# Layer 0 attention of a fused two-layer AdaLN transformer on 8 cores: column-tiled products in two groups a head pair instead of four

## The chip, the cores and the metric

One Trainium2 chip, all 8 cores (two dies of four), each running the same program on its own data. The time is device time in microseconds of the slowest core. Before the change it is 594.3 us, the median of 3 runs (593.84 to 595.72).

## What is computed

Two layers on x of 16 batches x 512 tokens x 128. Layer 0, cut to what matters here:

```python
h = _layernorm(x) * (1 + ca) + sa
q, k, v = (h @ W).reshape(b, n, 8, 64).transpose(0, 2, 1, 3)      # for Wq, Wk, Wv
attn = softmax(einsum('bhid,bhjd->bhij', q, k) * 64 ** -0.5)
x = x + ga * (einsum('bhij,bhjd->bhid', attn, v).reshape(b, n, 512) @ Wout + bout)
h = _layernorm(x) * (1 + cb) + sb
x = x + gb * ffn0(h)            # 8 experts by argmax of h @ w_gate, at most 100 tokens each, counted over all batches in order
```

Layer 1 is an attention of 16 heads with a relative bias and a mixture of 8 experts, on the same x. A core answers for 2 of the 16 batches. Of the others it needs only how many tokens chose each expert, as far as these counts are not yet full.

## The kernel before

**What runs.** The program is written by hand for the five engines. `path_steps(total)` makes one list of steps `(batch, (kind, ...))`, and each engine walks through this list and does its part of each step; semaphores tie the parts together. So the list is the order of work of every engine at once. Two lists are built: `SHORT`, of 4 batches (two early ones whose tokens are counted, then the core's own two), and `LONG`. After the first three batches a flag tells whether the counts are full, and then the short list goes on. The profiled executions run the short one: batches 0 and 1 are early (`ph.prefix`), 2 and 3 own.

**A head pair.** Layer 0 has 4 pairs of heads a batch. A pair p has these kinds of steps, with their engines:
- `proj0` p: queries and keys of the pair, 6 products of the full array (128 x 128 weights); ScalarE copies the high part (`hi0_up`), VectorE takes the low part (`lo0_up`).
- `max0` p, i for i 0 to 3: scores of the high parts alone, 2 products of 64 rows each that run side by side in the array (row-tiled); VectorE reduces them to negated row maxima, line 1068.
- `mt0` p: the maxima transposed, 4 transposes of the full array into bank Y; ScalarE copies them to `mrow`, line 857.
- `sc0` p, jc for jc 0 to 3: transposed scores of 128 keys, 3 x 2 row-tiled products and 2 that add `mrow`; ScalarE takes the exponential into `Pt[:, jc]`, line 867.
- `sum0` p, jc for jc 1 to 3: GpSimd adds `Pt` blocks into `PS`, lines 743 and 747.
- `pv0` p, jc: two column-tiled products V x Pt (128 x 64 weights, one head in each half of the columns) that add up over jc in bank O; after jc 3 ScalarE copies O out (`oc0_up`).
- `z0` p: two column-tiled products of ones x PS, the sums of the softmax, into bank Y; then `zt` (VectorE: transpose, reciprocal; ScalarE: spread the reciprocals, line 887) and `rz0` (VectorE: transpose, scale the pair's output, line 1088).

Scores, maxima, projections and values use a ring of three PSUM units of two banks in turn (`ring`, `NU = 3`). Products wait in `claim()` until the reader of the unit's last use is done: for maxima VectorE, for scores ScalarE, for a projection VectorE's low part. Bank Y (`side`) is one more such unit, for `mt0`, `z0`, `gates`, `out0`, `count`, `full`, `pos` and `ht` of layer 0 (the set `SIDE`).

**The order.** The loop at the end of `path_steps` goes over batches and pairs. For jc 0 to 3 it places `sc0` p, jc, then `pv0` one block behind: `pv0` of the pair before, 3, after the first scores, and `pv0` p, jc - 1 after the others. `max0` of the next pair follow in twos at jc 1 and 2, `z0` of the pair before at jc 1, `mt0` of the next pair, `zt` and `proj0` two pairs ahead at jc 3. `after0` and `before0` put the batch-wide pieces at places (p, jc) of a pair: `out0` (output product), `ln`, `lnb`, `ht` (layer norm: statistics, normed tile, its transposes) and `count` or `gate0` of the batch before, and `load`, `ln`, `lnb`, `scb`, `ht`, `gates`, `xp` of the batch after. `full`, the product behind the flag, follows at (3, 0).

**The gates.** `gates_step` on VectorE (line 1020) makes the gates in three operations from bank Y. The last one raises `gates_up`, and that is also what the next use of bank Y waits for (`freed_by`).

## Time and profile before

| | |
|---|---|
| median of 3 runs | 594.3 us |
| the profiled execution | 596.3 us |
| its span on the slowest core (core 2) | 594.6 us; the eight cores 588.8 to 594.6 |
| busy, share of that span | TensorE 558.0 us (94%), its weight loads 351.4 (59%), VectorE 375.1 (63%), ScalarE 337.0 (57%), GpSimd 268.9 (45%) |
| column-tiled O<-Pt,V of both layers, line 1322 | 105.2 us |
| row-tiled ring<-qk of layer 0 | 84.1 us |
| row maxima of layer 0, VectorE, line 1068 | 64 of 1,220 ns |
| exponential of layer 0, ScalarE, line 867 | 64 of 1,022 ns |
| sums over Pt, GpSimd, lines 747 and 743 | 32 of 2,387 ns, 16 of 2,405 ns |

Layer 0's loop over pairs runs from about 28 us (batch 0, pair 0) to 260 us. All TensorE products have one source line, 1322 (a helper), so they are told apart by the tiles they write and read and by their shapes. "128*64" is a product with 128 rows and 64 columns of weights (column-tiled), "64*128" a row-tiled one. A 32-bit product stands as two records, so the two products of one `pv0` or `z0` are "x4". TensorE's records overlap, since products are pipelined: what one costs is the distance of starts, not its length. A row's bracket gives the idle time before it and who ended it.

### The profile page before, as it was taken

The page shows a single profiled execution, that of the slowest core. Times are in us where ns is not written, and L with a number is a line of the kernel's source. Part 1 is how long each engine was busy: PE and PEld are TensorE (multiplying, and loading weights), DVE is VectorE, ACT ScalarE, POOL GpSimd, SP SyncE. Part 2 cuts the span into 40 slices and gives each one's busy share as a digit, 9 for nine tenths or more (in the row PEclk, how much of TensorE's full clock was granted, in tenths as well). Part 3 has the DMA queues.
Part 4 walks back from the last instruction along what each step waited for, and adds up shares of the span by engine and source line. Part 5 has one row for each costly group of instructions (what it writes and reads, how often), then busy time and mean ns, then how long its engine had stood idle before and what let it go on. Part 6 is the DMA issues. An engine that isn't in the chain of part 4 may idle for free.

```text
span 594.6 us, 8727 instructions; the slowest of 8 cores (588.8 to 594.6 us)
## 1 busy us (share of the span) xinstructions
PE 558.0 (94%) x3164; PEld 351.4 (59%) x3164; DVE 375.1 (63%) x683; ACT 337.0 (57%) x508; POOL 268.9 (45%) x224
## 2 busy tenths in 40 slices
PE   7899999999999999899988999999999989999994
PEld 6544455545554556444455445366767767888884
DVE  4557856785678555858676775875643376755554
ACT  4356664676466555445546556756566655555651
POOL 3146643664456445455222012405234445566663
PEclk9899999999999999889999899999999997999998
DMA  7207650000000000000000000000000000000000
GB/s 175 77 0 191 202 142 1 1 2 17 2 2 0 1 1 0 2 0 2 2 0 1 2 0 1 2 0 1 1 1 2 1 1 0 15 5 1 1 1 24
DMA packets 11169, 13.04 MB, mean 22 GB/s; under 512 B 1360, under 2 KB 8944, under 8 KB 11120
## 3 DMA queue, kind: packets, MB, share of 16 engines
q1 hardware_dynamic: 11120, 12.41, 7.8%
q8 instruction: 28, 0.46, 0.3%
q14 instruction: 21, 0.17, 0.1%
HBM read 11.86 MB, written 0.55 MB: 21 GB/s over the span
## 4 chain that ended last, share of the span: by engine, by line
PE 64%; DVE 18%; issue 8%; ACT 6%; POOL 2%; DMA 1%; SPq 0%; POOLq 0%; ACTq 0%; DVEq 0%
PE ring L1322 38%; PE O L1322 13%; PE Y L1322 9%; DVE nm L1195 3%; DVE nm L1068 3%; PE Y L1418 2%; DMA Pt<-wqkv 1%; ACT nrm L839 1%; DVE st L1040 1%; DVE th L1270 1%; ACT th L961 1%; DVE acc L1292 1%; POOL rstd L733 1%; PE ring L1592 1%; ACT Pt L930 1%
## 5 line engine op out<-in xcount | busy, mean ns | idle before, releaser
L799 POOL TENSOR_TENSOR hs<-hs,th 128x512 f32<-128x512 f32 x64 | 93.3, 1459 | 100.2 <-DVE th L1270 100.1
L1322 PE MATMUL O<-Pt,V 128*64 128x512 f32 (+1 forms) x512 | 105.2, 621 | 0.0
L867 ACT ACTIVATE Pt<-ring 128x1024 f32<-128x1024 f32 x64 | 65.4, 1022 | 60.5 <-PE ring L1322 59.1
L1322 PE MATMUL ring<-hT,w 128*128 128x512 f32 (+1 forms) x336 | 93.9, 415 | 2.3 <-DVE w L1002 1.0
L1270 DVE SCALAR_TENSOR_TENSOR th<-th,ring 128x512 f32<-128x512 f32 x64 | 44.0, 687 | 80.6 <-ACT th L961 80.4
L1068 DVE TENSOR_REDUCE nm<-ring 128x2 f32<-128x1024 f32 x64 | 75.2, 1220 | 28.4 <-PE ring L1322 28.2
L930 ACT ACTIVATE Pt<-ring 128x1024 f32<-128x1024 f32 x64 | 65.1, 1023 | 41.3 <-PE ring L1322 41.0
L1322 PE MATMUL ring<-qk 64*128 64x512 f32 x512 | 84.1, 438 | 4.4 <-DVE nm L1068 2.0
L1195 DVE TENSOR_REDUCE nm<-ring 128x2 f32<-128x1024 f32 x64 | 76.1, 1221 | 18.5 <-PE ring L1322 18.2
L747 POOL TENSOR_TENSOR PS<-PS,Pt 128x1024 f32<-128x1024 f32 x32 | 76.4, 2387 | 16.4 <-ACT Pt L867 15.7
L1322 PEld LDWEIGHTS ring<-qk 64*128 64x128 f32 x512 | 44.7, 190 | 51.7 <-issue 24.6
L958 ACT ACTIVATE hs<-ring 128x512 f32<-128x512 f32 x64 | 38.2, 596 | 64.5 <-PE ring L1322 64.5
L1322 PEld LDWEIGHTS ring<-hT,w 128*128 128x128 f32 (+1 forms) x336 | 59.1, 189 | 14.6 <-DVE w L1002 1.3
L743 POOL TENSOR_TENSOR PS<-Pt 128x1024 f32<-128x1024 f32 x16 | 38.5, 2405 | 42.2 <-PE Y L1322 32.7
L1322 PE MATMUL ring<-fT,w 128*128 128x512 f32 x192 | 54.0, 418 | 1.2 <-DVE w L1264 1.1
L1322 PEld LDWEIGHTS Y<-wd,hs 128*128 128x128 f32 x352 | 46.4, 194 | 9.1 <-issue 3.9
L1322 PE MATMUL Y<-wd,hs 128*128 128x128 f32 x352 | 47.6, 279 | 3.2 <-DVE acc L1292 2.0
L1322 PE MATMUL ring<-qk,xs 96*128 96x512 f32 x128 | 42.7, 425 | 5.7 <-DVE nm L1195 4.5
L1322 PE MATMUL ring<-xs,qk 128*128 128x512 f32 x128 | 45.5, 437 | 1.7 <-ACT xs L920 0.8
L733 POOL TENSOR_TENSOR rstd<-ve,neghalf 128x4 f32<-128x4 f32 x14 | 14.2, 1018 | 68.5 <-DVE ve L1049 68.5
L1322 PEld LDWEIGHTS ring<-fT,w 128*128 128x128 f32 x192 | 35.1, 194 | 16.4 <-issue 5.8
L1062 DVE TENSOR_TENSOR qk<-ring,qk 128x1024 fp32r<-128x1024 f32 x16 | 19.6, 1225 | 38.1 <-ACT qk L853 38.1
(191 smaller groups left out, 740.0 us busy)
## 6 DMA issues: line engine op xcount, KB each, us to landing
wgu<-wgu SPq DMA_DIRECT2D x8, 512.0 KB, 10.8
wd<-wd SPq DMA_DIRECT2D x8, 256.0 KB, 11.6
biasd<-tabx SPq DMA_DIRECT2D x1, 2048.0 KB, 12.6
xin<-x SPq DMA_DIRECT2D x4, 256.0 KB, 3.1
Pt<-wqkv SPq DMA_DIRECT2D x1, 768.0 KB, 8.2
Pt<-wmod SPq DMA_DIRECT2D x2, 256.0 KB, 4.9
out<-acc SPq DMA_DIRECT2D x4, 128.0 KB, 1.8
wgate<-wmod SPq DMA_DIRECT2D x2, 128.0 KB, 7.2
```

Of the source, the lines that this page charges most:

```text
L733: pool.tensor_tensor(rstd[:, :], ve[:, :], neghalf[:, :], ALU.pow).then_inc(pool_a.sem, pool_a.add())
L743: pool.tensor_tensor(PS[:, :, :], Pt[:, 0, :, :], Pt[:, 1, :, :], ALU.add).then_inc(ps0_up.sem, 1)
L747: pool.tensor_tensor(PS[:, :, :], PS[:, :, :], Pt[:, jc, :, :], ALU.add).then_inc(ps0_up.sem, 1)
L799: pool.tensor_tensor(hs[:, turn(ph, n), :], hs[:, turn(ph, n), :], th[:, n % 2, :], ALU.mult).then_inc(hs_up.sem, 1)
L867: act.activation(Pt[:, jc, :, :], unit(ph, "sc0", p, jc)[:, :, :], EXP, scale=SCALE0).then_inc(p0_up.sem, 1)
L930: act.activation(Pt[:, n % 4, :, :], unit(ph, "sc1", g, jc, hp)[:, :, :], EXP, scale=SCALE1).then_inc(p1_up.sem, 1)
L958: act.activation(hs[:, turn(ph, n), :], unit(ph, "gu", n)[:, 1, :], COPY, scale=0.5)
L1062: dve.tensor_tensor(qk[:, i, 1, :, :], unit(ph, "proj0", p)[:, :, :], as32(qk[:, i, 0, :, :]), ALU.subtract).then_inc(lo0_up.sem, 1)
L1068: dve.tensor_reduce(nm0[:, k, 0:65:64], unit(ph, "max0", p, k)[:, :, :], X, ALU.max, negate=True).then_inc(max0_up.sem, 1)
L1195: dve.tensor_reduce(nm1[:, g % 2, 2 * half:2 * half + 2, h], unit(ph, "max1", g, k)[:, :, :], X, ALU.max, negate=True).then_inc(max1_up.se ...
L1270: dve.scalar_tensor_tensor(th[:, n % 2, :], th[:, n % 2, :], 1.0, unit(ph, "gu", n)[:, 0, :], ALU.add, ALU.mult).then_inc(gs_up.sem, 1)
L1322: return pe.matmul(o, lhsT, rhs, start=start, stop=stop, **k)
```

## The change

It rewrites the order of steps for all batches but the last (`pair`, in place of the loop's body), and one release.
- `pv0` stands in two groups of two a pair: blocks 2 and 3 of the pair before, with `z0` behind them, after the first scores; blocks 0 and 1 of the pair itself after its third scores and the next pair's maxima.
- `max0` of the next pair come after the first scores' group, after the second scores, and two after the third scores.
- `v0` (values, full array) stand between and after the last maxima of pair 0. `zt` stands after the maxima, and the scaling `rz0` ahead of the projection instead of after it and all else of the pair. The spreading of the reciprocals has a step of its own, `rzb`.
- `ht` come after the second group, `out0` ahead of the first, `gates` after the second group of pair 3, `count` after the maxima of pair 2, `full` after the first scores of pair 3, now of batch 2 as before but with another piece ahead of it on bank Y. `load` moves from pair 1 to pair 0.
- Bank Y is released from the gates by VectorE's second operation, the last that reads it (`gread_up`), no longer by the third.

```diff
--- before.py
+++ after.py
@@ -59,6 +59,60 @@
             return [(k + 1, ("max0", 0, i)) for i in range(4)], (k + 1, ("mt0", 0))
         return [(first, ("max1", 0, i)) for i in range(8)], (first, ("mt1", 0))
 
+    def pair(k, p):
+
+        maxima, turned = ahead(k, p)
+        prev = (k, p - 1) if p else (k - 1, PAIRS - 1)
+
+        def beside(spot):
+            if k:
+                for s in {(1, "sc0"): [("out0",), ("ln", 1)], (1, "max1"): [("lnb", 1)], (1, "pv"): [("ht", 1)],
+                          (2, "max3"): [("count",)],
+                          (3, "sc0"): [("full",)] if k == EARLY else []}.get((p, spot), ()):
+                    add(k - 1, *s)
+            for s in {(0, "sc0"): [("load",)], (1, "end"): [("ln", 0)], (2, "sc0"): [("scb",)],
+                      (2, "max1"): [("lnb", 0)], (2, "pv"): [("ht", 0)], (3, "pv"): [("gates",)],
+                      (3, "end"): [("xp",)]}.get((p, spot), ()):
+                add(k + 1, *s)
+
+        add(k, "sc0", p, 0)
+        beside("sc0")
+        if k == 0 and p in (1, 2):
+            add(0, "init", 2 + p)
+        if prev[0] >= 0:
+            add(prev[0], "pv0", prev[1], 2)
+            add(prev[0], "pv0", prev[1], 3)
+            add(prev[0], "z0", prev[1])
+        if 0 < PAIRS * k + p <= E1:
+            add(k, "expert", PAIRS * k + p - 1)
+        steps.append(maxima[0])
+        add(k, "sc0", p, 1)
+        add(k, "sum0", p, 1)
+        steps.append(maxima[1])
+        beside("max1")
+        add(k, "sc0", p, 2)
+        add(k, "sum0", p, 2)
+        steps.append(maxima[2])
+        if p == 0 and k:
+            add(k, "v0", 0)
+        steps.append(maxima[3])
+        beside("max3")
+        if prev[0] >= 0:
+            add(prev[0], "zt", prev[1])
+        if p == 0 and k:
+            add(k, "v0", 1)
+        add(k, "pv0", p, 0)
+        add(k, "pv0", p, 1)
+        beside("pv")
+        add(k, "sc0", p, 3)
+        add(k, "sum0", p, 3)
+        steps.append(turned)
+        if prev[0] >= 0:
+            add(prev[0], "rzb", prev[1])
+            add(prev[0], "rz0", prev[1])
+        project(k, p)
+        beside("end")
+
     def project(k, p):
 
         k, p = k + (p + 2) // PAIRS, (p + 2) % PAIRS
@@ -66,16 +120,8 @@
 
     def after0(k, at):
 
-        chosen = [("gate0",)] if k >= first else [("count",)]
-        between = {(1, 0): [("out0",), ("ln", 1)], (1, 1): [("lnb", 1)], (1, 2): [("ht", 1)], (1, 3): chosen,
-                   (2, 0): [("pos",)] if k >= first else [], (3, 0): [("full",)] if k == EARLY - 1 else []}
-        for s in between.get(at, ()):
-            add(k, *s)
-
-    def before0(k, at):
-
-        between = {(1, 1): [("load",)], (1, 3): [("ln", 0)], (2, 0): [("scb",)],
-                   (2, 1): [("lnb", 0)], (2, 2): [("ht", 0)], (2, 3): [("gates",), ("xp",)]}
+        between = {(1, 0): [("out0",), ("ln", 1)], (1, 1): [("lnb", 1)], (1, 2): [("ht", 1)], (1, 3): [("gate0",)],
+                   (2, 0): [("pos",)]}
         for s in between.get(at, ()):
             add(k, *s)
 
@@ -101,41 +147,37 @@
     add(0, "mt0", 0)
     for k in range(total):
         for p in range(PAIRS):
+            if k < last:
+                pair(k, p)
+                continue
             maxima, turned = ahead(k, p)
             prev = (k, p - 1) if p else (k - 1, PAIRS - 1)
             for jc in range(NC):
                 add(k, "sc0", p, jc)
                 if jc:
                     add(k, "sum0", p, jc)
-                elif prev[0] >= 0:
+                else:
+                    if p == 0:
+                        add(prev[0], "pv0", prev[1], NC - 2)
                     add(prev[0], "pv0", prev[1], NC - 1)
-                if p == jc == 0 and k:
+                if p == jc == 0:
                     add(k, "v0", 0)
                     add(k, "v0", 1)
                 if jc:
                     add(k, "pv0", p, jc - 1)
-                if k == 0 and (p, jc) in ((1, 0), (2, 0)):
-                    add(0, "init", 2 + p)
-                if jc == 1 and prev[0] >= 0:
+                if jc == 1:
                     add(prev[0], "z0", prev[1])
-                if jc == 1 and 0 < PAIRS * k + p <= E1:
-                    add(k, "expert", PAIRS * k + p - 1)
                 if jc in (1, 2):
                     n = len(maxima) // 2
                     steps.extend(maxima[n * (jc - 1):n * jc])
                 if jc == 3:
                     steps.append(turned)
-                    if prev[0] >= 0:
-                        add(prev[0], "zt", prev[1])
+                    add(prev[0], "zt", prev[1])
+                    add(prev[0], "rzb", prev[1])
                     project(k, p)
-                if k:
-                    after0(k - 1, (p, jc))
-                if k < last:
-                    before0(k + 1, (p, jc))
-                else:
-                    before1(first, (p, jc))
-            if prev[0] >= 0:
-                add(prev[0], "rz0", prev[1])
+                after0(k - 1, (p, jc))
+                before1(first, (p, jc))
+            add(prev[0], "rz0", prev[1])
     groups = [(k, g) for k in range(first, total) for g in range(G)]
     for n, (k, g) in enumerate(groups):
         prev, nxt = groups[n - 1] if n else None, groups[n + 1] if n + 1 < len(groups) else None
@@ -161,6 +203,8 @@
                         add(last, "z0", PAIRS - 1)
                     if n == 0 and jc > 1:
                         add(last, ("zt", "rz0")[jc - 2], PAIRS - 1)
+                    if n == 0 and jc == 2:
+                        add(last, "rzb", PAIRS - 1)
                     if n == 1:
                         after0(last, (1, jc))
                     if n == 2:
@@ -481,6 +525,7 @@
 
 
         gates_up = signal("gates_up", 1, 1)
+        gread_up = signal("gread_up", 1, 1)
         ve_up = {n: signal(f"ve_up{n}", 1, int(n < 2)) for n in range(5)}
         nrm_up = {n: signal(f"nrm_up{n}", 1, int(n < 2)) for n in range(5)}
         hlo_up = {n: signal(f"hlo_up{n}", 1, int(n < 2)) for n in (0, 2, 3)}
@@ -533,7 +578,7 @@
 
             k = s[0]
             if k == "gates":
-                return gates_up, 0
+                return gread_up, 0
             if k == "ht":
                 return (h32_up[s[1]]), 0
             if k == "v0":
@@ -881,7 +926,7 @@
                 act.wait_ge(o0_up.sem, o0_up.at(ph.path, ph.k, p - 1))
                 act.activation(rz0, unit(ph, "z0", p)[:, 0, :], COPY).then_inc(zc_up.sem, 1)
 
-            def zt_step(ph, p):
+            def rzb_step(ph, p):
 
                 act.wait_ge(rz_up.sem, rz_up.at(ph.path, ph.k, p))
                 act.activation(rzb.rearrange("p (b c) -> p b c", c=QR),
@@ -972,7 +1017,7 @@
                                ).then_inc(wshi_up.sem, 1)
 
             run(act, {"init": init, "weights": weights, "lnb": lnb, "norm1": norm1, "ht": ht, "v0": v0, "proj0": proj0, "mt0": mt0, "sc0": sc0,
-                    "pv0": pv0, "z0": z0, "zt": zt_step, "gate0": gate0, "v1": v1,
+                    "pv0": pv0, "z0": z0, "rzb": rzb_step, "gate0": gate0, "v1": v1,
                       "tv": tv_step, "proj1": proj1, "mt1": mt1, "sc1": sc1, "d1": d1, "route": route, "gu": gu})
 
         @block.vector
@@ -1027,8 +1072,8 @@
                 dve.tensor_scalar(hv, gp, 0.0, 0.5, ALU.is_ge, ALU.subtract).then_inc(A.sem, A.add())
                 dve.wait_ge(A.sem, A.n)
 
-                dve.scalar_tensor_tensor(g, hv, 4.0, gp, ALU.mult, ALU.mult).then_inc(A.sem, A.add())
-                dve.wait_ge(A.sem, A.n)
+                dve.scalar_tensor_tensor(g, hv, 4.0, gp, ALU.mult, ALU.mult).then_inc(gread_up.sem, 1)
+                dve.wait_ge(gread_up.sem, gread_up.at(ph.path, t))
                 dve.scalar_tensor_tensor(g, g, 0.5, hv, ALU.max, ALU.mult).then_inc(gates_up.sem, 1)
 
             def ln(ph, n):
```

TensorE, ordinary pair (batch 0, pair 1), before; from the first scores of the pair to the transposes of the next pair's maxima. Names with a number are units of the ring; `<-qk` x2 are maxima, `<-qk` x6 with `<-mrow,onesr` x2 scores.

```order
L1322 MATMUL ring2<-qk 128x512 x6
L1322 MATMUL ring2<-mrow,onesr 128x512 x2
L1322 MATMUL O<-Pt,V 64x512 x2
L1322 MATMUL ring0<-qk 128x512 x6
L1322 MATMUL ring0<-mrow,onesr 128x512 x2
L1322 MATMUL O<-Pt,V 64x512 x2
L1322 MATMUL Y<-PS,ones 64x512 x2
L1322 MATMUL ring1<-qk 128x512 x2
L1322 MATMUL ring2<-qk 128x512 x2
L1322 MATMUL ring0<-qk 128x512 x6
L1322 MATMUL ring0<-mrow,onesr 128x512 x2
L1322 MATMUL O<-Pt,V 64x512 x2
```

The same engine and pair after the change:

```order
L1367 MATMUL ring2<-qk 128x512 x6
L1367 MATMUL ring2<-mrow,onesr 128x512 x2
L1367 MATMUL O<-Pt,V 64x512 x4
L1367 MATMUL Y<-PS,ones 64x512 x2
L1367 MATMUL ring0<-qk 128x512 x2
L1367 MATMUL ring1<-qk 128x512 x6
L1367 MATMUL ring1<-mrow,onesr 128x512 x2
L1367 MATMUL ring2<-qk 128x512 x2
L1367 MATMUL ring0<-qk 128x512 x6
L1367 MATMUL ring0<-mrow,onesr 128x512 x2
L1367 MATMUL ring1<-qk 128x512 x2
L1367 MATMUL ring2<-qk 128x512 x2
```

The first two `O<-Pt,V` have become one group, and six uses of the ring now follow each other, where a column-tiled group stood after every scores. `ring0` is used again for the third scores one scores and one maxima after the maxima that it held.

VectorE between pairs 1 and 2 of batch 1, before: behind the low part of a projection (L1062) and the first operations of the counting of batch 0 stand its last two (L1149, L1151), the statistics of the next batch (L1040 to L1049), the scaling of the old pair (L1085, L1088) and the maxima of the next pair (L1068).

```order
L1149 TENSOR_REDUCE cs<-oh 128x8
L1151 SCALAR_TENSOR_TENSOR cs<-cs,valid 128x8
L1040 BN_STATS st<-xin 128x6 x4
L1045 BN_AGGR mv<-st 128x2 x4
L1048 TENSOR_SCALAR negmean<-mv 128x4
L1049 TENSOR_SCALAR ve<-mv 128x4
L1085 STREAM_TRANSPOSE th<-th 128x512
L1088 TENSOR_TENSOR oT<-oT,th 128x512
L1068 TENSOR_REDUCE nm<-ring 128x2 x4
```

And after, with the low part in its new place (L1107):

```order
L1130 STREAM_TRANSPOSE th<-th 128x512
L1133 TENSOR_TENSOR oT<-oT,th 128x512
L1107 TENSOR_TENSOR qk<-ring,qk 128x1024
L1085 BN_STATS st<-xin 128x6 x4
L1090 BN_AGGR mv<-st 128x2 x4
L1093 TENSOR_SCALAR negmean<-mv 128x4
L1094 TENSOR_SCALAR ve<-mv 128x4
L1113 TENSOR_REDUCE nm<-ring 128x2 x4
```

The scaling has moved ahead of the low part, the counting behind the maxima; the statistics now stand directly ahead of the maxima.

How often TensorE's tiling changes, counted in the list of steps from the first scores of batch 0 to the values of batch 3 (a transition is from what stands in the row's name to what follows the arrow):

| | before | after |
|---|---|---|
| rows or full -> columns | 48 | 24 |
| columns, full or transposes -> rows | 52 | 37 |
| columns -> transposes | 12 | 5 |
| rows -> transposes | 5 | 12 |
| columns -> full | 6 | 4 |
| rows -> full | 0 | 9 |

## Rows read from the trace of the kernel before

**Rows 1.** The page: busy us and share of the span.
```profile
PE 558.0 (94%) x3164; PEld 351.4 (59%) x3164; DVE 375.1 (63%) x683; ACT 337.0 (57%) x508; POOL 268.9 (45%) x224
```

**Rows 2.** Timeline of PE, batch 0, pair 1: start us, length us, what.
```profile
39.93 0.96 PE L1322 MATMUL ring<-qk 64*128 64x512 f32 x6
...
43.19 1.08 PE L1322 MATMUL O<-Pt,V 128*64 128x512 f32 x4
44.10 1.03 PE L1322 MATMUL Y<-PS,ones 128*64 128x512 f32 x4
45.06 1.42 PE L1322 MATMUL ring<-qk 64*128 64x512 f32 x10
46.31 0.40 PE L1322 MATMUL ring<-mrow,onesr 64*128 64x512 f32 x2
46.64 1.08 PE L1322 MATMUL O<-Pt,V 128*64 128x512 f32 x4
47.65 1.55 PE L1322 MATMUL ring<-qk 64*128 64x512 f32 x10
...
49.35 1.08 PE L1322 MATMUL O<-Pt,V 128*64 128x512 f32 x4
50.70 0.63 PE L1418 MATMUL Y<-ident,nm 128*128 128x128 f32 x4 [0.26 <-DVE nm L1068]
...
52.64 0.96 PE L1322 MATMUL ring<-qk 64*128 64x512 f32 x6
53.44 0.40 PE L1322 MATMUL ring<-mrow,onesr 64*128 64x512 f32 x2
```

**Rows 3.** Timeline of PE around "full" (batch 2, pair 3).
```profile
188.54 1.08 PE L1322 MATMUL O<-Pt,V 128*64 128x512 f32 x4
191.08 0.39 PE L1322 MATMUL Y<-cs,ones 128*128 128x8 f32 x2 [1.46 <-DVE gates L1032]
...
195.01 1.03 PE L1322 MATMUL Y<-PS,ones 128*64 128x512 f32 x4
```

**Rows 4.** Timeline of DVE at the same place: the last of the gates.
```profile
190.34 0.69 DVE L1032 SCALAR_TENSOR_TENSOR gates<-gates,att 128x512 f32<-128x512 f32 x1
```

**Rows 5.** Windows of core 0, then core 2: busy PE, PEld, DVE, ACT, POOL, granted clock, DMA.
```profile
191.40:195.40 4.00, 3.81 (x25) 1.47 (x22) 2.36 (x4) 1.62 (x2) 1.89 (x2) 1.00 0.00 0
...
191.40:195.40 4.00, 4.00 (x15) 1.74 (x16) 2.27 (x4) 1.02 (x1) 1.44 (x2) 0.57 0.00 0
```

**Rows 6.** Timeline of PE with the normed tile's transposes (batch 0, pair 2).
```profile
60.37 0.85 PE L1322 MATMUL ring<-qk 64*128 64x512 f32 x4
61.15 0.65 PE L1374 MATMUL Y<-ident,nrm 128*128 128x128 f32 x4
...
62.87 1.08 PE L1322 MATMUL O<-Pt,V 128*64 128x512 f32 x4
63.88 0.66 PE L1418 MATMUL Y<-ident,nm 128*128 128x128 f32 x4
```

**Rows 7.** Timeline of DVE: maxima, low part, statistics of the next batch.
```profile
45.60 2.36 DVE L1068 TENSOR_REDUCE nm<-ring 128x2 f32<-128x1024 f32 x2 [1.13 <-PE ring L1322]
...
53.81 1.23 DVE L1062 TENSOR_TENSOR qk<-ring,qk 128x1024 fp32r<-128x1024 f32 x1 [2.35 <-ACT qk L853]
54.95 0.86 DVE L1040 BATCH_NORM_STATS2 st<-xin 128x6 f32<-128x128 f32 x4
```

**Rows 8.** Timeline of DVE: one maximum in batch 3.
```profile
247.38 1.22 DVE L1068 TENSOR_REDUCE nm<-ring 128x2 f32<-128x1024 f32 x1
```

**Rows 9.** Timeline of PE: maxima that wait for that one.
```profile
248.65 0.49 PE L1322 MATMUL ring<-qk 64*128 64x512 f32 x2 [0.63 <-DVE nm L1068]
```

**Rows 10.** Timeline of ACT: the exponential of the scores that end at 46.31.
```profile
46.75 1.02 ACT L867 ACTIVATE Pt<-ring 128x1024 f32<-128x1024 f32 x1 [0.98 <-PE ring L1322]
```

**Rows 11.** Timeline of ACT: the two activations of a normed tile.
```profile
121.90 0.78 ACT L832 ACTIVATE hT<-Y,modc 128x512 fp32r<-128x512 f32 x1 [0.32 <-PE Y L1374]
122.58 0.77 ACT L833 ACTIVATE h<-Y,modc 128x512 f32<-128x512 f32 x1
```

## The prediction

> **What bounds the kernel now.** I read the page's busy shares first: TensorE is busy for 558.0 us, 94% of the span [rows 1], and no other engine passes 63%. So what matters is TensorE's own order of work and the few places where it waits. The second view is TensorE's timeline over one ordinary head pair of layer 0 [rows 2]: it has almost no idle, and a pair takes 12.71 us (its first scores start at 39.93, those of the next at 52.64). What is to be seen there is not the length of a row but the distance from one start to the next. A step is two concurrent 64-row products of 512 columns. The row of three steps lasts 0.80 us (52.64 to 53.44), that of five 1.25 (45.06 to 46.31): a step is 0.23 us, and the first one after a change of tiling 0.34. The last step before the column-tiled products is 0.33 (46.31 to 46.64). Two column-tiled products followed by others of the same tiling take 0.91 (43.19 to 44.10), entered from the same tiling but left for another 0.96 (44.10 to 45.06), entered and left 1.01 (46.64 to 47.65). With a steady half of 0.43, an entry costs 0.05 and a leaving 0.10 on this side of the border.
>
> The third view is where TensorE does wait. In an ordinary pair it is one place, the transposes of the row maxima, idle 0.26 us for VectorE's fourth maximum [rows 2]; start to start that is 1.35 where 1.01 stands without a wait, so about 0.32, in 6 of the 12 pairs that change. A smaller one stands in the row of ten at 47.65, which lasts 1.55 us where that at 45.06 lasts 1.42: the fourth block of maxima waits for a unit of the ring, and starts without its weights loaded ahead. That is 0.11 us at least; some ten pairs have it, or a like small wait, 1.8 us in sum. And there is one large wait: the product of "full" starts 2.54 us after the last group before it (188.54 to 191.08), 1.53 more than the usual 1.01, because its PSUM bank was last used by the gates of the next batch, and VectorE ends these at 191.03 [rows 3, 4]. It stands on every core. On core 2 the granted clock falls after it: 0.57 in the mean over 191.4 to 195.4, most of it at the lower level of 1.2 GHz, where core 0 keeps 1.00 [rows 5]. From 191.08 to 195.01 the work takes 3.93 us instead of 0.32 + 1.13 + 0.91 at full clock, 1.6 more. Waits of the changed stretch are thus 1.9 + 1.8 + 1.5 + 0.3 of small ones = 5.5 us on most cores, and 7.1 on core 2.
>
> **What the change does to the border crossings.** Only batches 0 to 2 of the four that run are changed: 12 pairs, up to the values of the last batch. From the two tables of steps I counted what TensorE enters. Column-tiled stretches: 48 before, 24 after. Row-tiled: 52 and 37. Full-array work entered from either tiling: 23 and 30, because the values of the next products and the transposes of the maxima now follow row-tiled scores.
> - Into columns: 0.10 on the last step before, 0.05 on the first inside = 0.15 us. 24 fewer: 3.5 us.
> - Into rows: 0.10 on what is left, 0.11 on the first step = 0.21 us. 15 fewer: 3.1 us.
> - Into full products: the trace has them from columns alone; I take 0.2, as into rows. 7 more: 1.4 us lost.
> - Into transposes: from columns 1.01 - 0.91 = 0.10 and a slower first one, 0.13 in all; from rows the four products last 0.78 (60.37 to 61.15) instead of 0.34 + 0.23, so 0.21, with the slower first one 0.25 [rows 6]. The twelve for the maxima change from 0.13 to 0.25, five for the normed tile the other way: 0.9 lost.
>
> The sum is 4.3 us saved, if nothing waits. The Trainium skill (TensorEngine Tiling (Array Packing), section Key Properties) says that changing the tiling mode drains TensorE; the trace agrees, and the drain is partly hidden. With the fixed part that TensorE: Matmul & The Clock Gate gives for a lone warm product (398 cycles, 0.166 us), an estimate by that rule would be 32 fewer crossings = 5.3 us, one more than mine.
>
> **What the change does to the waits.** All of it follows from one new order after z0: a block of maxima, scores, maxima, scores, maxima, maxima, with no products of P and V between, on a ring of three units, each of which must be read by VectorE or ScalarE before it is used again. Let t be the start of the first maxima. They end for their reader at t + 0.54 (the maximum of the product at 45.06 starts at 45.60). Two maxima in a row take 2.36, one 1.22 [rows 7, 8], and where products wait for one, as at 248.65, TensorE starts 0.05 after its end at 248.60 [rows 8, 9]. So the unit is free at t + 1.82. The scores between need 0.34 + 4 x 0.23, the next maxima 0.23: the third scores could start at t + 1.50. They wait 0.32, and restart without weights loaded ahead, 0.11: 0.43 us. The next maxima need the exponential of the second scores, ready at 1.03 + 0.39 + 0.045 + 1.02 + 0.055 = t + 2.54 [rows 10], and come at t + 2.85: free by 0.3, and their weights by 0.07. The fourth needs VectorE's second maximum, t + 2.97, and comes at t + 3.08: 0.1 for the weights. In the two pairs with the values of the next batch these stand between, and the 0.1 falls away. Ring waits: 12 x 0.43 + 9 x 0.1, less for the first, cold pair = 5.7 us.
> - The transposes of the maxima now come 3.0 us after the fourth maxima instead of 2.1, so the 0.32 goes in every pair: VectorE is done at t + 5.6, they come at t + 6.5.
> - The normed tile ("ht" 0, in pair 2, three times): its transposes used to be 2.1 us ahead of those of the maxima, now 1.1. Both use bank Y, which is free after two activations, 0.78 and 0.77, the second of which starts 0.68 after the first [rows 11]: 0.5 each, 1.45 us.
> - The gates in pair 3: VectorE works through the maxima and the reciprocals until t + 6.5, then two operations of 0.69 [rows 4] before bank Y is free (the third no longer counts, by the new semaphore); t + 7.9 where TensorE comes at 7.5. 0.4 twice, 0.15 for the short gates of batch 1: 0.95 us.
> - VectorE late at t + 0.54: in three pairs the statistics of the next batch (1.5 us from 54.95) follow the low part of the projection (1.23), which now stands behind the scaling of the old pair instead of ahead of it [rows 7]. I get 0.35 us of lateness, 1.1 us for three.
> - "full" now asks for bank Y after the maxima's row, not after gates: its 1.53 goes; the z0 behind it may wait 0.1.
> - P and V: the products of blocks 2 and 3 need exponentials that are 3 us old; z0 needs GpSimd's third sum (2.4 us each, three a pair), which is ready 1.3 us early. Costs nothing; if GpSimd ran more than 1.3 us late, z0 would wait for it in each pair.
> - The load on SP moves from pair 1 to pair 0 and is wanted a pair later: nothing.
>
> After the change the waits are 5.7 + 1.45 + 0.95 + 1.1 + 0.1 = 9.3 us, against 5.5 (7.1 on core 2).
>
> **The sum.** Most cores: 4.3 + 5.5 - 9.3 = 0.5 us less. Core 2: 4.3 + 7.1 - 9.3 = 2.1 less. The time is that of the slowest core, and which core that is hangs on where the clock falls; I take 0.9. The profiled execution is 596.3 us (span 594.6), the median of the runs 594.3: I forecast 595.4 for the one, **593.4 us** for the other. About 0.3% (1.8 us) is what a measurement of this kernel can tell from no change. The ends: crossings 3.3 to 5.3 us, the ring 3 to 9.
>
> **Rivals.**
> - *Faster, 590.8.* The ring waits come out at half, as the third scores' 0.32 shrinks when a reader is released earlier than modelled ends tell, and the core that was slowest loses the 1.6 us at the lower clock. For it: the ends of products in the trace are modelled, and all six pairs with a wait lose it. Against: the 0.54 and 0.055 are seen again and again. 593.4 - 2.6.
> - *Slower, 597.* Ring starvation: VectorE comes later to the first maxima in every pair, not in three. Its queue at the border of two pairs is scaling, low part, maximum, and the scaling takes longer when GpSimd works beside it. It decides from the point where VectorE starts later than t + 0.54. At 0.3 us more a pair, 12 x 0.3 = 3.6 us: 597.0. The Trainium skill (Perfetto Trace Analysis, Optimization Strategy) has it that the same gap repeating on the engine that should be saturated can mean too little PSUM for the next tile; the block above is such a case.
> - *The crossings cost little.* If the 0.1 and 0.2 were what any change of operand costs, the 4.3 falls to about 1, and the time is 596.7. Against: pv0 to z0 changes bank and operands within one tiling at 0.91.
>
> **How the numbers follow.** The forecast (crossings saved, most of it given back in the ring) gets 0.44 and its own range is 592.5 to 595.5. Faster than 592.5, by the first rival or its half: 0.35. Slower than 596.1: 0.13 for the starved ring, 0.08 for cheap crossings. The range, 590.3 to 597.2, reaches to both sides.
>
> **What would show it.** In an ordinary pair of the changed profile: z0 after two column groups in a row, 0.91 + 0.86 + 0.96 from the first to the next rows; the third scores 0.43 later than 1.50 after the first maxima, idle before them ended by VectorE's maximum; no wait at the transposes of the maxima; pairs of about 12.4 us instead of 12.7. "full" without idle and all cores at clock 1.00 there. A pair of 12.0 or less says that the ring does not bind; over 12.8, with idle for VectorE in every pair, the slower rival. Column-tiled groups that still cost 1.01 for each two products would make the count of crossings wrong.

## The result, and the profile after

| | before | after |
|---|---|---|
| median of 12 runs each, taken in turns | 595.66 us | 593.13 us |
| ratio, with its 95% interval | | 0.9952 (0.9937 to 0.9967) |
| the profiled execution | 596.3 us | 593.2 us |
| its span on the slowest core; the eight cores | 594.6 us (core 2); 588.8 to 594.6 | 591.5 us (core 5); 583.5 to 591.5 |

One of the 12 runs on each side was far slower than the rest (623.9 and 652.1 us, the latter with one die at a lower clock), and the ratio leaves these two out.

The time came out where it was forecast (593.4, own range 592.5 to 595.5), but the change is worth 2.5 us, not 0.9: over 12 runs the kernel before stands at 595.7, 1.4 above the median of three from which the forecast started. That the two times agree to 0.3 us is luck: a start that was 1.4 us too low and a gain that was 1.6 us too small cancel. For the profiled execution 595.4 was forecast and 593.2 measured. A gain of more than 1.8 us (a time below 592.5, counted from 594.3) had been given a chance of 0.35. The change is faster by 0.48%.

The page of the profile after, busy us of each engine:

```profile
PE 550.2 (93%) x3164; PEld 350.1 (59%) x3164; DVE 379.4 (64%) x683; ACT 335.5 (57%) x508; POOL 269.8 (46%) x224
```

TensorE is busy for 7.8 us less than in [rows 1] with the same 3164 records. Its timeline over an ordinary pair (batch 0, pair 1, core 5; start us, length us, what):

```profile
40.52 0.96 PE L1367 MATMUL ring<-qk 64*128 64x512 f32 x6
...
41.65 1.94 PE L1367 MATMUL O<-Pt,V 128*64 128x512 f32 x8
43.42 1.03 PE L1367 MATMUL Y<-PS,ones 128*64 128x512 f32 x4
44.38 1.20 PE L1367 MATMUL ring<-qk 64*128 64x512 f32 x8
45.41 0.39 PE L1367 MATMUL ring<-mrow,onesr 64*128 64x512 f32 x2
45.64 0.39 PE L1367 MATMUL ring<-qk 64*128 64x512 f32 x2
46.26 0.97 PE L1367 MATMUL ring<-qk 64*128 64x512 f32 x6 [0.22 <-DVE nm L1113]
...
47.85 1.94 PE L1367 MATMUL O<-Pt,V 128*64 128x512 f32 x8
...
50.86 0.65 PE L1463 MATMUL Y<-ident,nm 128*128 128x128 f32 x4
51.27 1.64 PE L1367 MATMUL ring<-hT,w 128*128 128x512 f32 x6
52.84 0.98 PE L1367 MATMUL ring<-qk 64*128 64x512 f32 x6
```

The pair takes 12.32 us (40.52 to 52.84), where it took 12.71 [rows 2]. Four column-tiled products with z0 behind them take 1.77 + 0.96 (41.65 to 43.42 to 44.38): within the tiling a step is 0.43, and only the first and the last pay. The third scores (46.26) come 0.62 after the second maxima (45.64) instead of 0.23, and idle for VectorE's first maximum. The transposes of the maxima (50.86) wait for nothing. The same engine in the pairs with the normed tile and with the gates:

```profile
58.79 0.96 PE L1367 MATMUL ring<-qk 64*128 64x512 f32 x6 [0.43 <-DVE nm L1113]
...
64.45 0.66 PE L1463 MATMUL Y<-ident,nm 128*128 128x128 f32 x4 [0.41 <-ACT h L878]
...
72.09 0.97 PE L1367 MATMUL ring<-qk 64*128 64x512 f32 x6 [0.16 <-DVE nm L1113]
...
137.91 0.65 PE L1463 MATMUL Y<-ident,nm 128*128 128x128 f32 x4 [0.38 <-DVE gates L1075]
```

And around "full" (batch 2, pair 3), where [rows 3] had 1.46 us of idle:

```profile
187.53 0.40 PE L1367 MATMUL ring<-mrow,onesr 64*128 64x512 f32 x2
187.86 0.39 PE L1367 MATMUL Y<-cs,ones 128*128 128x8 f32 x2
188.18 1.94 PE L1367 MATMUL O<-Pt,V 128*64 128x512 f32 x8
190.13 1.08 PE L1367 MATMUL Y<-PS,ones 128*64 128x512 f32 x4
```

**The stretch.** The whole time is noisy by a microsecond, since it is that of the slowest core; the changed part can be measured more finely on each core, from the first products with mrow of batch 0 to the first values of batch 3. Core 0 before, then core 3 after:

```profile
29.00 0.45 PE L1322 MATMUL ring<-mrow,onesr 64*128 64x512 f32 x2
...
203.83 0.96 PE L1322 MATMUL ring<-w,hT 128*128 128x512 f32 x3
```

```profile
29.74 0.42 PE L1367 MATMUL ring<-mrow,onesr 64*128 64x512 f32 x2
...
202.04 1.20 PE L1367 MATMUL ring<-w,hT 128*128 128x512 f32 x4
```

174.8 us before (six cores between 174.8 and 174.9; core 6, whose clock fell a little, 175.3; core 2, which the clock cost 1.6, 176.5) and 172.3 after (six cores between 172.3 and 172.4, the other two 172.9 and 173.0): 2.5 us less. "The stretch" below is always this. To divide it, I took for every TensorE step the distance to the next start, and what of it exceeded the usual distance of its kind by more than 0.06 us. These excesses, the waits and the restarts behind them, sum to 6.1 us before (24 places, core 0) and 9.6 after (38 places, core 3). Waits thus grew by 3.5 us and the rest of the stretch, which I take for the crossings, fell by 2.5 + 3.5 = 6.0. The split is less sure than the 2.5, by some 0.5 us: in several of the small places TensorE is not idle, and a longer step there can as well be counted to a crossing.

### The profile page after: what moved, and what is told of

Its sections match the earlier page's. It is cut to its first block, busy times and chain, and to the rows that moved or that the text cites. A ratio compares the mean times of both kernels' runs of the same rounds, so it can differ in the third digit from the quotient of the medians.

```text
span 591.5 us, 8727 instructions; the slowest of 8 cores (583.5 to 591.5 us)
## 1 busy us (share of the span) xinstructions
PE 550.2 (93%) x3164; PEld 350.1 (59%) x3164; DVE 379.4 (64%) x683; ACT 335.5 (57%) x508; POOL 269.8 (46%) x224
## 4 chain that ended last, share of the span: by engine, by line
PE 63%; DVE 19%; issue 7%; ACT 7%; POOL 2%; DMA 1%; SPq 0%; POOLq 0%; ACTq 0%; DVEq 0%
PE ring L1367 36%; PE O L1367 13%; PE Y L1367 9%; DVE nm L1113 4%; DVE nm L1240 3%; PE Y L1463 2%; DVE st L1085 1%; DMA Pt<-wmod 1%; DVE th L1315 1%; ACT nrm L884 1%; ACT th L1006 1%; DVE qk L1107 1%; POOL rstd L778 1%; ACT Pt L912 1%; PE Y L1419 1%
## 5 line engine op out<-in xcount | busy, mean ns | idle before, releaser
L1367 PE MATMUL O<-Pt,V 128*64 128x512 f32 (+1 forms) x512 | 99.1, 612 | 0.0
L1367 PE MATMUL ring<-fT,w 128*128 128x512 f32 x192 | 52.4, 408 | 1.4 <-DVE w L1309 1.2
L836 POOL TENSOR_SCALAR qk<-ks,mask 128x512 fp32r<-128x512 f32 x32 | 22.6, 723 | 45.7 <-DVE ks L1233 45.7
```

Source lines behind the costliest of these rows:

```text
L836: pool.tensor_scalar(K1[g % 2][:, h, :], as32(ks[:, :]), mask[:, h:h + 1], 1.0, ALU.mult, ALU.mult).then_inc(km_up.sem, 1)
L1367: return pe.matmul(o, lhsT, rhs, start=start, stop=stop, **k)
```

## The experiments

Each ran beside the kernel before; ratios are to that. Stretches are those of the cores on which the clock did not fall in it; in runs 1 and 3 too few were spared, and it is said there.

**1. Four groups again, in the new order.**

```diff
-            add(prev[0], "pv0", prev[1], 2)
             add(prev[0], "pv0", prev[1], 3)
...
         add(k, "sum0", p, 1)
+        if p or not k:
+            add(k, "pv0", p, 0)
         steps.append(maxima[1])
...
         add(k, "sum0", p, 2)
+        if p or not k:
+            add(k, "pv0", p, 1)
         steps.append(maxima[2])
...
         add(k, "sum0", p, 3)
+        add(k, "pv0", p, 2)
...
```

> The changed kernel with everything in its new place, but P and V again in four groups of two products a pair (block 0 after the second scores, 1 after the third, 2 after the fourth, 3 after the next pair's first), but for pair 0 of batches 1 and 2, where 0 and 1 stay together. Measured on the stretch from batch 0's first scores to the values of batch 3, on cores whose clock did not fall in it: 174.8 us before, 172.3 with the change. My theory (crossings cost 0.15 into columns and 0.21 into rows; the ring wait of 0.43 a pair is what the grouping costs): in an ordinary pair 0.49 us more for crossings, the ring wait of 0.43 gone, a wait of 0.3 for VectorE's fourth maximum back, the waits of bank Y (3 x 0.48, 2 x 0.45, 0.26) and the late first maximum (3 x 0.27) gone. Sum: about +0.6, 172.9 us, and no idle before the third scores. Rival (the gain is the grouping alone and the waits are as they are): 22 more entries, +5 us or more, 177. Rival (crossings are cheap, the gain came from full and the other places): 171 or less.

Measured: 601.62 us, ratio 1.010 (1.007 to 1.014); stretch 180.9 on the best three cores, 8.6 more. On every core the clock fell in it; on these three it was at the lower level for some 3.4 us (core 1: mean 0.75 in 184 to 188 and 0.82 in 188 to 192), an estimate of at most 1.7 us lost. Far more than either theory said, even so. The ring waits did go; bank Y took their place (core 1, batch 0 pair 3, then batch 1 pair 2):

```profile
74.37 1.08 PE L1370 MATMUL O<-Pt,V 128*64 128x512 f32 x4
76.50 0.66 PE L1466 MATMUL Y<-ident,nm 128*128 128x128 f32 x4 [1.04 <-DVE gates L1078]
...
119.54 1.06 PE L1370 MATMUL Y<-wg,h 128*128 128x8 f32 x8
122.15 0.65 PE L1422 MATMUL Y<-ident,nrm 128*128 128x128 f32 x4 [1.55 <-DVE sm L1178]
```

In the change a group of 1.9 us stands between the routing product and the normed tile, both of which use bank Y. Without it they stand back to back, and the second waits for two short VectorE operations queued behind the fourth maximum. Two waits of 1.55 and three of 1.04 to 1.3 are 6.6 us. So the run says less about grouping than about the places: the batch-wide pieces are placed for this grouping, and the two can't be judged apart by undoing one alone.

**2. One more crossing each way, in 10 pairs.**

```diff
+        else:
+            add(k, "pv0", p, 0)
         steps.append(maxima[3])
...
-        add(k, "pv0", p, 0)
+        if p == 0 and k:
+            add(k, "pv0", p, 0)
         add(k, "pv0", p, 1)
```

> The changed kernel with one more border crossing each way in 10 of the 12 pairs: the group of blocks 0 and 1 is cut by the next pair's fourth maxima. Nothing gets a new wait: VectorE has the fourth maximum 1.9 us after its products, the transposes come 2.5 after. Theory: 0.15 + 0.21 = 0.36 us a pair, +3.6 us on the stretch (172.3 to 175.9) and on the whole time. Rival (cheap crossings, what looked like a crossing is a change of operands): under +1 us.

Measured: 594.98 us, ratio 0.999 (0.998 to 1.001); stretch 175.4 (six cores 175.4 to 175.5), 3.1 more. The excesses fell by 0.3 to 0.4 us (9.3 against 9.6), so the ten crossings there and back cost some 3.5 us, 0.35 each, where the forecast had 0.15 + 0.21 = 0.36. That crossings are cheap is refuted.

**3. VectorE's first two maxima at half length** (it leaves out 256 of 512 columns of blocks 0 and 1 of the maxima of pairs 1 to 3 in three batches).

```diff
-                dve.tensor_reduce(nm0[:, k, 0:65:64], unit(ph, "max0", p, k)[:, :, :], X,
+                n = S // 2 if k < 2 and t < ph.path.last and p else S
+                dve.tensor_reduce(nm0[:, k, 0:65:64], unit(ph, "max0", p, k)[:, :, 0:n], X,
```

> The changed kernel where VectorE reduces only 256 of the 512 columns of each head for the first two blocks of maxima of pairs 1 to 3 of batches 0 to 2: the softmax of these rows is shifted by a smaller maximum. The readers of the ring units are 0.5 us shorter, TensorE's work is the same. Theory (the third scores wait for the first maxima's reader): no idle before the third scores in these 9 pairs, the lateness of pair 2 gone as well: 9 x 0.43 + 3 x 0.27, less 0.3 for the cold first pair = -4.3 us, stretch 172.3 to 168.0. Rival (the wait is for something else, the exponential or the tiling itself): under 1 us less.

Measured: 595.26 us, ratio 0.999 (0.997 to 1.001). On one core, 6, the stretch is 170.4, 1.9 less where 4.3 was expected; on the others it is up to 176.9. In the nine pairs with shorter maxima the third scores no longer wait (but for 0.11 us in pair 2 of batch 0, core 6), and in pair 3, whose maxima are whole, they still do (0.17). This shows that VectorE's maximum held them. But the next reader is close behind, and most cores stall elsewhere. Core 1, batch 1 pair 2, VectorE, GpSimd and TensorE:

```profile
115.26 1.74 DVE L1178 SCALAR_TENSOR_TENSOR sm<-sm,rev 128x32 f32<-128x32 f32 x1
...
118.78 2.79 DVE L1102 TENSOR_TENSOR hT<-h,hT 128x512 fp32r<-128x512 f32 x1
```

```profile
114.59 2.37 POOL L792 TENSOR_TENSOR PS<-PS,Pt 128x1024 f32<-128x1024 f32 x1
118.67 2.35 POOL L792 TENSOR_TENSOR PS<-PS,Pt 128x1024 f32<-128x1024 f32 x1 [1.72 <-ACT Pt L912]
```

```profile
118.14 1.19 PE L1368 MATMUL ring<-hT,w 128*128 128x512 f32 x4
121.63 0.73 PE L1368 MATMUL ring<-hT,w 128*128 128x512 f32 x2 [2.29 <-DVE hT L1102]
122.29 1.17 PE L1368 MATMUL ring<-qk 64*128 64x512 f32 x6
```

The low part of h takes 2.79 us, where the changed kernel has 0.63, and ends half a microsecond behind GpSimd's sum that began just ahead of it (121.57 against 121.02). TensorE waits 2.3 us, and then runs partly at the lower clock: six products (122.29) take 0.96 to the next row instead of 0.80. In batches 1 and 2 core 6 has no such long operation and a stretch of 170.4; cores 1 and 5 have one each, 174.2 (in part at the lower clock) and 172.6; the other five two each, 176.0 to 176.9. A faster VectorE had moved its operation into GpSimd's sum.

**4. The kernel before, with only the gates moved** behind `full`, to the end of pair 3.

```diff
-                   (2, 1): [("lnb", 0)], (2, 2): [("ht", 0)], (2, 3): [("gates",), ("xp",)]}
+                   (2, 1): [("lnb", 0)], (2, 2): [("ht", 0)], (3, 3): [("gates",), ("xp",)]}
```

> The kernel before with one edit: gates and xp of the next batch stand at the end of pair 3 instead of pair 2, so that full no longer waits for the gates to leave bank Y. Theory: the wait of 1.53 us at full goes on every core, 174.8 to 173.3 on the stretch, and no core falls to the lower clock after it; whole time 1.5 to 2 us less. If this is so, the change owes 1.5 of its 2.5 us to one moved piece. Rival: the next user of bank Y or VectorE's longer queue at the border of two batches takes the wait over: under 0.5 us less.

Measured: 592.11 us, ratio 0.993 (0.991 to 0.995); stretch 172.8 on three cores, 2.0 less where 1.5 was expected, and the excesses 4.2 instead of 6.1. Besides the wait at "full", one of 0.36 at the z0 behind it is gone (core 0 before). TensorE at "full" (core 2):

```profile
186.59 1.08 PE L1322 MATMUL O<-Pt,V 128*64 128x512 f32 x4
187.60 0.39 PE L1322 MATMUL Y<-cs,ones 128*128 128x8 f32 x2
187.92 0.97 PE L1322 MATMUL ring<-qk 64*128 64x512 f32 x6
```

One piece at another place gives 2.0 of the 2.5 us; everything else, the regrouping with the pieces moved for it and the new release of bank Y, gives 0.5. Both kernels again, side by side on one chip:

> The kernel before with only the gates at the end of pair 3, a second time, beside the whole change on the same chip: 592.1, stretch 172.8 us, all theories alike. It is here to compare with the changed kernel.

> The changed kernel as it is, a second time: 593.1 us, stretch 172.3 us. It is here as the measure for the other three.

Measured: 591.44 us, 0.992 (0.990 to 0.993), and 592.09, 0.993 (0.992 to 0.995); stretches 172.8 and 172.3. The two cannot be told apart in time.

**5. The first maxima early**, ahead of the products of P and V.

```diff
+        steps.append(maxima[0])
         if prev[0] >= 0:
             add(prev[0], "pv0", prev[1], 2)
...
-        steps.append(maxima[0])
         add(k, "sc0", p, 1)
```

> The changed kernel, with the first block of row maxima of each of the 12 pairs computed right behind the first scores, ahead of the products of P and V and of z0, so that VectorE can read it 2.8 us earlier; no crossing is added or removed. Theory (ring of three units, the third scores wait for VectorE's first maximum, 0.33 us and 0.105 for a restart without weights): this wait goes in all 12 pairs, with the 0.27 that the late statistics add in three: 5.2 + 0.8 us. The next reader then binds: the third maxima need the exponential of the second scores, free 2.31 us after these begin, and come at 2.18, so 0.13 + 0.10 a pair, 2.8 us, perhaps 0.1 more at the fourth. Stretch from the first to the last batch's values 172.3 -> 169.9 us on most cores, time 590.8 (ratio 0.991 to 0.993). Rival A (VectorE is simply full here: what it is not late for at the third scores it is late for elsewhere): the stretch stays at 172 and another wait for VectorE shows. Rival B (the wait at the third scores comes from elsewhere, such as ScalarE): the rows at the third scores keep their 0.3 us idle, 172.3.

Measured: 593.23 us, 0.995 (0.993 to 0.997); stretch 174.3, 2.0 more instead of 2.4 less. The wait at the third scores is gone in the ordinary pairs (in three pairs 0.25 to 0.27 us are left, and the restart), and yet the ordinary pair takes 12.59 us, not less than 12.32. TensorE, its weight loads and ScalarE (core 4):

```profile
39.13 0.40 PE L1367 MATMUL ring<-mrow,onesr 64*128 64x512 f32 x2
39.60 0.50 PE L1367 MATMUL ring<-qk 64*128 64x512 f32 x2
40.03 1.94 PE L1367 MATMUL O<-Pt,V 128*64 128x512 f32 x8
```

```profile
45.08 0.19 PEld L1367 LDWEIGHTS ring<-qk 64*128 64x128 f32 x2 [0.27 <-ACT Pt L912]
45.51 0.19 PEld L1367 LDWEIGHTS ring<-qk 64*128 64x128 f32 x2 [0.24 <-DVE nm L1113]
```

```profile
38.43 1.03 ACT L898 ACTIVATE qk<-ring 128x1024 fp32r<-128x1024 f32 x1 [0.47 <-PE ring L1367]
39.56 1.03 ACT L912 ACTIVATE Pt<-ring 128x1024 f32<-128x1024 f32 x1
```

The maxima of the next pair need that pair's high part, projected just before, and ScalarE has it at 39.46: they come 0.47 behind the row ahead of them instead of 0.23, and 0.11 for the restart. I had overlooked this dependence. Then the ring's other readers show: the fourth maxima wait for VectorE's second, 0.20 and 0.10. The theory and rival B fell; rival A named the outcome (another wait shows), but neither its size nor the first of its two causes.

**6. Three moves**: as 5, with the statistics ahead of the transposes of the maxima, and the normed tile's transposes exchanged with the routing counts.

```diff
-                          (2, "max3"): [("count",)],
+                          (2, "pv"): [("count",)],
-            for s in {(0, "sc0"): [("load",)], (1, "end"): [("ln", 0)], (2, "sc0"): [("scb",)],
-                      (2, "max1"): [("lnb", 0)], (2, "pv"): [("ht", 0)], (3, "pv"): [("gates",)],
+            for s in {(0, "sc0"): [("load",)], (1, "sum3"): [("ln", 0)], (2, "sc0"): [("scb",)],
+                      (2, "max1"): [("lnb", 0)], (2, "max3"): [("ht", 0)], (3, "pv"): [("gates",)],
...
+        beside("sum3")
         steps.append(turned)
...
```

> The same early first maxima, and two more moves: the statistics of the next batch (ln 0) ahead of the transposes of the maxima in pair 1, where VectorE idles for ScalarE, instead of at the pair's end (with a wait for GpSimd's reading of the old mean, long past, in front of the new mean); and in pair 2 the transposes of the normed tile ahead of P and V, with the routing counts behind these, so that bank Y has its two activations behind it 1.9 us earlier. Theory: the 0.48 us at the transposes of the maxima in three pairs 2 goes, 1.45 us, and nothing takes its place but some 0.2 where the normed tile is not ready; the statistics cost nothing any more in either case. Stretch 168.5 to 168.8 us, time about 589.5. Rival (bank Y then waits for the routing's two VectorE operations, which stand behind the fourth maximum): the wait stays at 0.4, ended by VectorE instead of ScalarE, and the stretch is as in the run with one move, 169.9.

Measured: 597.30 us, 1.001 (0.999 to 1.003); stretch 176.0. The rival's wait came, 0.44 us for VectorE's routing operation; its stretch of 169.9 did not, since run 5 itself gave 174.3. A second wait came with it, 0.68 at the normed tile's own transposes where 0.2 was expected (core 3):

```profile
119.55 0.63 PE L1422 MATMUL Y<-ident,nrm 128*128 128x128 f32 x4 [0.68 <-ACT nrm L885]
...
124.60 0.66 PE L1466 MATMUL Y<-ident,nm 128*128 128x128 f32 x4 [0.44 <-DVE sm L1178]
```

**7. The old release of bank Y.**

```diff
-                return gread_up, 0
+                return gates_up, 0
```

> The changed kernel, with bank Y given free after all three VectorE operations of the gates, as before the change, instead of after the second. Theory: VectorE ends the third one 0.7 us later, and TensorE comes to the transposes of the maxima before the second is done, so that wait grows from 0.27 and 0.45 us to about 1.15 in two pairs, and one of about 0.7 appears in the pair with the short gates: 1.6 us in sum, stretch 173.9, time 594.6. Rival (the third operation ends while TensorE waits for the fourth maximum's reader anyway): no change, 172.3.

Measured: 593.65 us, 0.996 (0.994 to 0.998); stretch 174.4, 2.1 more (expected 1.6), and the excesses 11.7, also 2.1 more. All of it stands at the transposes behind the gates; those in pair 3 of batch 0 (core 3), for whose row the change has 0.19:

```profile
74.63 0.66 PE L1463 MATMUL Y<-ident,nm 128*128 128x128 f32 x4 [0.79 <-DVE gates L1077]
```

The interval of the time overlaps with that of the change, so the time alone shows nothing; the stretch and the waits decide.

**8. The two orders mixed**: two groups only in pair 1, and in pair 0 of batch 0; four elsewhere, gates as in run 4.

```diff
+    def grouped(k, p):
+
+        return p == 1 or k == p == 0
...
+        if not grouped(k, p):
...
+            add(k, "pv0", p, 0)
+            add(prev[0], "z0", prev[1])
...
```

> The two orders mixed: two column groups a pair in pair 1 of each changed batch and in pair 0 of batch 0 alone; the other pairs keep four groups, with the pieces beside them where they were before, but gates and xp of the next batch at the end of pair 3, so that full is ahead of them. From the distances between the transposes of the maxima in the traces at hand: pair 1 grouped takes 12.29 and 16.59 us against 12.75 and 17.16; pair 0 of batch 0 some 0.5 less, once its moved group is counted; pairs 2 and 3 are shorter in the old order (13.2 and 12.8 against 13.6 and 12.9, 14.15 against 14.6, 12.75 and 13.1 against 13.8 and 14.4), since the waits for bank Y appear only where the column groups stand together. Theory (each wait belongs to its pair and does not move on): stretch 172.8 of the run with the late gates, less 0.46 + 2 x 0.56 + 0.5 = 170.7 us; time 590.0, ratio 0.990. Rival (the grouped pair hands its delay to the next, as when the first maxima were put early): stretch 172.5 or more, 592.

Measured: 592.83 us, 0.993 (0.991 to 0.996); stretch 171.7, the shortest of the kernels that compute everything, but only 1.1 below run 4 where 2.1 was expected. Pair 1 of batch 1, core 0, TensorE and VectorE:

```profile
101.48 0.97 PE L1394 MATMUL ring<-qk 64*128 64x512 f32 x6 [0.79 <-DVE nm L1140]
```

```profile
97.28 0.69 DVE L1170 TENSOR_TENSOR nrm<-Y,gates 128x512 f32<-128x512 f32 x1 [1.27 <-PE Y L1394]
...
100.06 0.17 DVE L1120 TENSOR_SCALAR negmean<-mv 128x4 f32<-128x4 f32 x1
...
100.20 2.35 DVE L1140 TENSOR_REDUCE nm<-ring 128x2 f32<-128x1024 f32 x2
```

The first maxima now come one group (0.86 us) earlier behind the output product, and VectorE still works on that batch's residual and statistics until 100.2. The wait for the ring is 0.79 instead of 0.16. I had added up lengths of pairs from two traces, as if a pair brought its own waits into any neighbourhood.

**9. The statistics early, alone.**

```diff
-            for s in {(0, "sc0"): [("load",)], (1, "end"): [("ln", 0)], (2, "sc0"): [("scb",)],
+            for s in {(0, "sc0"): [("load",)], (1, "sum3"): [("ln", 0)], (2, "sc0"): [("scb",)],
...
+        beside("sum3")
         steps.append(turned)
...
```

> The changed kernel, with only the statistics of the next batch (ln 0) moved from the end of pair 1 to ahead of the transposes of its maxima, where VectorE idles 2 us for ScalarE. Theory (the third scores of pair 2 wait longer because VectorE starts late on the first maximum): the wait there falls from 0.43 to 0.46 us to the 0.16 to 0.22 of the other pairs, three times 0.27: stretch 172.3 -> 171.5 us, time 592.3. Rival (VectorE's low part of the projection, not the statistics, is what ends late): the wait stays, 172.3.

Measured: 592.45 us, 0.994 (0.992 to 0.996); stretch 172.05, 0.3 less, not 0.8. The wait it aimed at did fall, from 0.46 to 0.17 (core 2, batch 1, pair 2):

```profile
113.40 0.97 PE L1370 MATMUL ring<-qk 64*128 64x512 f32 x6 [0.17 <-DVE nm L1116]
```

Pair 2 is shorter by 0.27 in both later batches (14.32 against 14.59 us from transposes to transposes), and pair 3, which waits for the gates, longer by 0.16 and 0.26 (13.93 and 14.62 against 13.77 and 14.36).

## Why the forecast was near, and why the gain was not

**Crossings saved: forecast 4.3, found 6.0.** This step failed: the term for scores to transposes was mis-sized. The price of going between rows and columns held (0.35 against 0.36, run 2). But the forecast charged 0.25 for row-tiled scores to transposes, from [rows 6], and 12 of these stand ahead of the transposes of the maxima now. There it costs 0.09 on the last step with mrow (0.32 instead of 0.23) and 0.055 on the first transpose: 0.15. The five transposes of the normed tile that left the place measured in [rows 6] do save 0.12 each. So the 0.9 us "lost" is 12 x 0.02 lost and 5 x 0.12 gained, 0.4 gained: 1.3 of the 1.7 missing. The other 0.4 lie within what the split of the stretch can tell (see the 0.4 at the gates' products below). The estimate by the Trainium skill's rule (TensorEngine Tiling (Array Packing), Key Properties) had been 5.3 us, which is nearer to the 6.0 than the forecast's own 4.3; that estimate took one price for every change of tiling, the trace has 0.13 to 0.21.

**Waits after: forecast 9.3, found 9.6.** Term by term, from the distances on core 3: third scores 0.33 in seven pairs, 0.37 in one and 0.60 in three, with 0.11 more for each restart (forecast 0.32 and 0.11; the 0.27 more in the three is VectorE's late start, forecast 0.35); the normed tile 0.48 three times, just as said; the gates 0.26, 0.45, 0.45 (0.15, 0.4, 0.4); z0 behind "full" 0.24 (0.1). The 0.1 at the fourth maxima did not appear: a wait at the third scores leaves the fourth maxima late by enough. Another 0.7 stands in the cold first pair, which the forecast had put near nothing, and 0.4 within the gates' own products. TensorE has no idle at these: the first of them behind a column-tiled group takes 0.32 where it took 0.21, in three places, which could as well be called a crossing. Counted so, waits are 9.3 and the crossings saved 5.7. The ring thus took less than forecast (5.7 us against 5.7 + 1.1), the places that had no term took the rest.

**Waits before: forecast 5.5, found 6.1.** 0.6 us of small ones were missed, 0.36 of them at the z0 behind "full".

**The sum.** 6.0 + 6.1 - 9.6 = 2.5 us, against 4.3 + 5.5 - 9.3 = 0.5. The shape forecast, crossings saved and most of it given back in the ring, is what the trace shows; the difference of two such sums carried all the error, 1.7 + 0.6 - 0.3 = 2.0 us. For core 2 the forecast had 2.1; the profiled executions give 176.5 - 172.4 = 4.1, the same 2.5 and the 1.6 that the clock had cost there.

**Rivals.** The ring waits did not come out at half (0.33 + 0.11 against 0.43), so the mechanism of the faster rival is refuted, although the measured gain of 2.5 us is nearer to its 3.5 than to 0.9. The starved ring is refuted as to the outcome: VectorE is late in three pairs, not twelve. Its cause was real, though: the scaling at the border of two pairs takes 1.24 us beside GpSimd's sum instead of 0.69, and in the three late pairs VectorE works from this scaling to the first maximum without idle (core 3, 110.47 to 114.22). By these numbers the 0.55 us alone would more than account for the lateness of 0.27; this is an estimate, no run took them away. Run 9 took the statistics out of the same queue instead. Cheap crossings are refuted by run 2.

**The clock.** In the last batch, whose order is almost unchanged, TensorE waits for maxima, and on some cores the clock then falls. Core 0 and core 1 of the profile after (busy PE, PEld, DVE, ACT, POOL, granted clock, DMA):

```profile
248.00:252.00 4.00, 4.00 (x17) 1.64 (x13) 1.57 (x3) 1.83 (x3) 2.12 (x2) 0.50 0.00 0
```

```profile
248.00:252.00 4.00, 4.00 (x24) 2.18 (x22) 1.70 (x4) 3.40 (x5) 3.26 (x2) 1.00 0.00 0
```

0.50 is the lower level, 1.2 GHz. From the first values of batch 3 to the last products with mrow takes 63.8 us at full clock and up to 66.5 where it falls. Seven of eight cores fell before the change and three after, but the slowest core is among the fallen in both profiled executions (66.5 us in each), so the difference of their times has nothing of it. Why a core is spared was only looked at, not tried.

## What to carry to other kernels

- Before a rewrite of an order, try its cheapest piece alone. Here the move of one piece with a shared bank gave 2.0 of 2.5 us.
- A wait taken away by moving work early (runs 5, 6, 9) or by making it shorter (run 3) came back, in part or more than whole, at a later reader of the same ring or bank; walk through every later wait on that engine, and check what the early piece itself needs.
- A forecast that is the difference of two sums of 10 us is as good as its least measured term: take the price of a transition from a place with the same neighbours on both sides.

## What the runs showed of the hardware

**VectorE is held by GpSimd's sum.** A VectorE operation with both inputs in SBUF took 2.79 us instead of 0.63, with GpSimd's two-input sum of 2.35 us running beside it, and which cores had it goes with their stretches (run 3). The clearest case is a routing operation of 128x32, in the kernel before (core 0), where no sum runs beside it, and in the change (core 3), with the sum:

```profile
113.77 0.19 DVE L1132 SCALAR_TENSOR_TENSOR sm<-sm,rev 128x32 f32<-128x32 f32 x1
```

```profile
119.70 1.22 DVE L1177 SCALAR_TENSOR_TENSOR sm<-sm,rev 128x32 f32<-128x32 f32 x1
```

```profile
118.51 2.36 POOL L792 TENSOR_TENSOR PS<-PS,Pt 128x1024 f32<-128x1024 f32 x1
```

It ends 0.05 us behind the sum (120.92 against 120.87). The same operation takes 1.51 us in run 9 (core 2) and 1.74 in run 3 (core 1), and again ends 0.05 behind the sum, as in all 112 cases of all the traces where it begins inside one; the low part of h and the scaling, of 128x512, end some 0.55 behind it. So its length follows from what is left of the sum. Who began first decides: in run 3 the low part of h keeps its 0.63 where it starts up to 0.08 us behind the sum's start, and the sum then takes 2.95 us; from 0.09 us on it is held, for 2.8 us. The change itself put the routing operation into the sum, and no wait of TensorE follows from it there.

The Trainium skill (GPSIMD Engine Reference, Specifications) has it that the two engines share their way into SBUF, and contend where a VectorE instruction has two inputs there; the trace agrees in these rows. The forecast's own sum had counted GpSimd's sums as no part of VectorE's time; only its slower rival named them. No run took the sum away from one of these places alone.
